# Output projection and FFN in one block, with output weights loaded during the attention heads

## The diff under test

The two last blocks become one. `h_fm` is allocated for the whole program and everything of the first two blocks that used to have memory of its own (`c_fm`, `kpe_lo`, `Qp`, the buffers of the latent block, keys, values and their weights) lies in it. GpSimd loads 14 of the 16 output weight pieces, cast to bf16 on the way, during heads 9 to 15 into the parts of it that are no longer read; two (12 and 15) follow when the heads have ended, and then the first six pieces of the FFN. The projection goes by units of 128 tokens by 512 columns through six banks (`P[u % 6]`). VectorE adds the input and takes `bn_stats` of each; ScalarE takes the root and applies the norm, with bias and scale, into `y_bf`. The tile is transposed two and two groups at a time through banks 6 and 7, within the matmuls of the next tile, and copied out by ScalarE and VectorE in turn; those of the last tile lie within the FFN's first gate and up. The input and the stored rows now go by SyncE's queue. The loops of the FFN are otherwise as they were. The rest of the diff is renamed memory and semaphores and the removal of `out_projection`, which is printed above.

```diff
+        free = T["spare"]
+        qbw = [free[:, i * QL:(i + 1) * QL] for i in range(NR)]
+        f0 = NR * QL
+        cosf = free[:, f0:f0 + S]
+        sinf = free[:, f0 + S:f0 + 2 * S]
...
+        kcos = Qp[0:64, 7 * S + 1024:8 * S].bitcast(F32)
...
+        free = T["spare"][:, 2 * D:]
+        kfm = [free[:, i * S:(i + 1) * S] for i in range(2)]
+        vt = [free[:, 2 * S + i * TC * 256:2 * S + (i + 1) * TC * 256] for i in range(2)]
...
+                def load_out(hv):
+                    gp.dma_start(out=T["h_fm"][:, hv * D:(hv + 1) * D], in_=io["ow_l"][hv]).then_inc(T["ow_in"], 16)
                 for r in range(ROWS):
                     diagonal(r)
+                    if r == 9 * TC + 4:
+                        gp.wait_ge(khi_in, 16)
+                        gp.wait_ge(score, seg0(9 * TC))
+                        for hv in (13, 14, 4):
+                            load_out(hv)
+                    if r > 9 * TC and r % TC == 8:
+                        h = r // TC - 1
+                        gp.wait_ge(score, seg0((h + 1) * TC))
+                        load_out(5 + h - 8)
+                    if r == TC * (H - 1) + 4:
+                        gp.wait_ge(kprod, H * NP)
+                        gp.wait_ge(vprod, H * 4)
+                        for hv in range(4):
+                            load_out(hv)
                     if r % TC == TC - 1 and r // TC + 3 < H:
                         load_weights(r // TC + 3)
-                gp.wait_ge(khi_in, 16)
+                gp.wait_ge(T["ow_in"], 16 * len(T["ow_early"]))
...
-def out_projection(nc, io, T, S):
+def output_and_ffn(nc, io, T, S, out_hbm):
...
+        ow = [h_fm[:, i * D:(i + 1) * D] for i in range(DC)]
+        c0 = DC * D
+        y = [h_fm[:, c0 + i * 2 * D:c0 + (i + 1) * 2 * D].bitcast(F32) for i in range(2)]
+        y_bf = [h_fm[:, c0 + 4 * D + i * D:c0 + 4 * D + (i + 1) * D] for i in range(2)]
+        xst = [x1p[:].bitcast(F32), dsb[:]]
...
+        order = [hv for hv in T["ow_early"]] + [hv for hv in range(DC) if hv not in T["ow_early"]]
+        late = [hv for hv in range(DC) if hv not in T["ow_early"]]
+        def turned_to(t, g):
+            return OX[:].rearrange("p (d t) -> p d t", t=S)[:, 4 * g:4 * g + 4, t * 128:(t + 1) * 128]
...
+                for hv in late:
+                    gp.dma_start(out=ow[hv], in_=io["ow_l"][hv]).then_inc(ow_late, 16)
...
+                for t in range(TC + 1):
+                    if t < TC:
+                        after(sp, y_sum, 4 * (t - 1))
+                        sp.dma_start(out=xst[t % 2], in_=io["x"][t * 128:(t + 1) * 128, :]).then_inc(x_in[t % 2], 16)
+                    if t > 0:
+                        sp.wait_ge(y_ok, t)
+                        sp.dma_start(out=x1_rows[(t - 1) * 128:t * 128, :],
+                                     in_=y_bf[(t - 1) % 2]).then_inc(x1_st[(t - 1) % 2], 16)
+                sp.wait_ge(y_sum, 4 * TC)
                 sp.dma_start(out=dsb[:], in_=io["downs_b"]).then_inc(scales, 16)
+                for par in range(2):
+                    sp.wait_ge(x1_st[par], 16 * (TC // 2))
...
+                def transposes(t, g):
+                    pe.wait_ge(y_ok, t + 1)
+                    m = 4 * t + g
+                    if m >= 2:
+                        pe.wait_ge(y_dve if g % 2 else y_act, m // 2)
+                    for i in range(4):
+                        mm = pe.matmul(P[6 + g % 2][:, i * 128:(i + 1) * 128],
+                                       y_bf[t % 2][:, (4 * g + i) * 128:(4 * g + i + 1) * 128], cI[:],
+                                       start=True, stop=True)
+                    mm.then_inc(y_turn, 1)
+                pe.wait_ge(T["ow_in"], 16 * len(T["ow_early"]))
+                for t in range(TC):
+                    for j in range(4):
+                        u = 4 * t + j
+                        after(pe, y_sum, u - 5)
+                        for i, hv in enumerate(order):
+                            if u == 0 and hv == late[0]:
+                                pe.wait_ge(ow_late, 16 * len(late))
+                            mm = pe.matmul(P[u % 6][:], OX[:, hv * S + t * 128:hv * S + (t + 1) * 128],
+                                           ow[hv][:, j * 512:(j + 1) * 512], start=(i == 0), stop=(i == DC - 1))
+                        mm.then_inc(y_mm, 1)
+                        if t > 0 and j in (1, 2):
+                            transposes(t - 1, 2 * j - 2)
+                            transposes(t - 1, 2 * j - 1)
+                pe.wait_ge(y_sum, 4 * TC)
...
+                            if k == 0:
+                                transposes(TC - 1, 2 * j)
+                                transposes(TC - 1, 2 * j + 1)
+                        if k == 0:
+                            pe.wait_ge(y_act, 2 * TC)
+                            pe.wait_ge(y_dve, 2 * TC)
...
+                def copy_turned(t, g):
+                    act.wait_ge(y_turn, 4 * t + g + 1)
+                    act.copy(turned_to(t, g), P[6][:].rearrange("p (a b) -> p a b", a=4)).then_inc(y_act, 1)
+                for t in range(TC):
+                    c = 2 * (t % 2)
+                    if t > 0:
+                        copy_turned(t - 1, 0)
+                        copy_turned(t - 1, 2)
+                    act.wait_ge(y_var, t + 1)
+                    act.activation(rs1[:, c:c + 1], rs1[:, c:c + 1], AF.Sqrt).then_inc(y_root, 1)
+                    act.wait_ge(y_nm, t + 1)
+                    if t >= 2:
+                        act.wait_ge(y_turn, 4 * (t - 1))
+                        act.wait_ge(x1_st[t % 2], 16 * (t // 2))
+                    act.activation(y_bf[t % 2], y[t % 2], AF.Identity, bias=rs1[:, c + 1:c + 2],
+                                   scale=rs1[:, c:c + 1]).then_inc(y_ok, 1)
...
+                def copy_turned(t, g):
+                    dve.wait_ge(y_turn, 4 * t + g + 1)
+                    dve.tensor_copy(turned_to(t, g), P[7][:].rearrange("p (a b) -> p a b", a=4)).then_inc(y_dve, 1)
+                for t in range(TC):
+                    b, c = t % 2, 2 * (t % 2)
+                    dve.wait_ge(x_in[b], 16 * (t // 2 + 1))
+                    after(dve, y_ok, t - 1)
+                    for j in range(4):
+                        u, cols = 4 * t + j, slice(j * 512, (j + 1) * 512)
+                        dve.wait_ge(y_mm, u + 1)
+                        dve.tensor_add(y[b][:, cols], P[u % 6][:], xst[b][:, cols]).then_inc(y_sum, 1)
+                        dve.wait_ge(y_sum, u + 1)
+                        dve.bn_stats(st1[:, b * 24 + j * 6:b * 24 + (j + 1) * 6], y[b][:, cols]).then_inc(y_stat, 1)
+                        if t > 0 and j in (1, 2):
+                            copy_turned(t - 1, 2 * j - 1)
+                    dve.wait_ge(y_stat, 4 * (t + 1))
+                    dve.bn_aggr(mv1[:, c:c + 2], st1[:, b * 24:(b + 1) * 24]).then_inc(y_mv, 1)
+                    dve.wait_ge(y_mv, t + 1)
+                    dve.tensor_scalar(rs1[:, c:c + 1], mv1[:, c + 1:c + 2], 1.0, EPS_LN,
+                                      op0=ALU.mult, op1=ALU.add).then_inc(y_var, 1)
+                    dve.wait_ge(y_root, t + 1)
+                    dve.reciprocal(rs1[:, c:c + 1], rs1[:, c:c + 1]).then_inc(y_rs, 1)
+                    dve.wait_ge(y_rs, t + 1)
+                    dve.scalar_tensor_tensor(rs1[:, c + 1:c + 2], mv1[:, c:c + 1], -1.0, rs1[:, c:c + 1],
+                                             op0=ALU.mult, op1=ALU.mult).then_inc(y_nm, 1)
+                copy_turned(TC - 1, 1)
...
-        with ExitStack() as phA:
-            T["c_fm"] = sb(phA, "c_fm", [128, LATC * S])
-            T["kpe_lo"] = sb(phA, "kpe_lo", [128, S])
-            T["Qp"] = sb(phA, "Qp", [128, 8 * S])
-            latent(nc, io, T, S)
-            attention(nc, io, T, S)
-        with ExitStack() as phO:
-            T["stage"] = [sb(phO, f"stage{i}", [128, 512], F32) for i in range(2)]
-            out_projection(nc, io, T, S)
-        ffn(nc, io, T, S, out_hbm)
+        T["ow_in"] = open_sems(nc, es, "ow_in")[0]
+        T["h_fm"] = h_fm = sb(es, "h_fm", [128, IC * S // 2])
+        T["c_fm"], T["kpe_lo"], T["Qp"] = h_fm[:, 0:4 * D], h_fm[:, 4 * D:5 * D], h_fm[:, 5 * D:13 * D]
+        T["spare"] = h_fm[:, 13 * D:]
+        T["ow_early"] = [13, 14, 4, 5, 6, 7, 8, 9, 10, 11, 0, 1, 2, 3]
+        latent(nc, io, T, S)
+        attention(nc, io, T, S)
+        output_and_ffn(nc, io, T, S, out_hbm)
```

More of the change, by code:

```diff
@@ L57, in latent @@
         xq = [Qp[:, x0 + i * 2048:x0 + (i + 1) * 2048] for i in range(NX)]
-        qbw = [sb(f"qbw{i}", [128, QL]) for i in range(NR)]
-        cosf = sb("cosf", [128, S])
-        sinf = sb("sinf", [128, S])
+        free = T["spare"]
[3 more added lines that the diff above has]
+        sinf = free[:, f0 + S:f0 + 2 * S]
         cRotT = sb("cRotT", [128, 128])
@@ L63, in latent @@
         ones = sb("ones32", [128, 128], F32)
-        rbc = sb("rbc", [128, S], F32)
```

(55 more changed lines are left out.)

## What the kernel has to compute

```python
x = L0_attn_hidden_states                       # (8, 2048, 2048) float32
x = _layernorm(x + _L0_attn_ref(x, ...))        # its last step: return attn @ o_w.T
x = _layernorm(x + _L0_ffn_ref(x, ...))

def _L0_attn_ref(...):
    q  = rmsnorm(x @ q_a_w.T) @ q_b_w.T         # 16 heads, 128 + 64 (rotary)
    kv = rmsnorm(ckv) @ kv_b_w.T                # 512 latents, 16 heads, 128 + 128
    probs = softmax(causal(q k^T * scale))
    return (probs @ v) @ o_w.T                  # 2048 x 2048

def _L0_ffn_ref(...):
    g = (x @ gate_w.T) * gate_s                 # 2048 -> 5632
    u = (x @ up_w.T) * up_s
    return ((silu(g) * u) @ down_w.T) * down_s

def _layernorm(x, eps=1e-5):
    return (x - mean(x)) / sqrt(var(x) + eps)
```

## Baseline

| stretch (core 7) | PE busy | DVE busy | ACT busy | granted PE clock | DMA GB/s |
|---|---|---|---|---|---|
| 1550 to 1600 us, first weights of the projection | 17.67 us of 50 | 8.53 | 10.45 | 0.57 | 209 |
| 1600 to 1650 us | 27.75 | 14.00 | 7.52 | 0.70 | 123 |
| 1850 to 1900 us, projection by token tiles | 38.05 | 18.81 | 4.59 | 0.86 | 64 |
| 1950 to 2000 us, its end | 26.92 | 20.99 | 4.59 | 0.78 | 40 |
| 2100 to 2150 us, FFN | 50.00 | 6.00 | 4.81 | 1.00 | 74 |

### Its profile

How to read it: one execution, slowest core, us unless ns; L and a number is a source line. 1 busy time by engine, 2 the same in 40 slices (tenths; PEclk the granted TensorE clock), 3 DMA queues, 4 the chain that set the end, 5 groups by cost and what they waited for, 6 DMA issues and landing times. The chain is left out here.

```text
span 3845.0 us, 49304 instructions; the slowest of 8 cores (3833.1 to 3845.0 us)
## 1 busy us (share of the span) xinstructions
PE 3376.5 (88%) x17144; PEld 1586.9 (41%) x17144; DVE 1241.7 (32%) x2147; ACT 888.0 (23%) x1700; POOL 356.6 (9%) x643
## 2 busy tenths in 40 slices
PE   7999987777777776377769999999999999999998
PEld 3444444444444443133324444444444444444443
DVE  2335446565565655133331111110212111110114
ACT  1220016566666655200000011110000111110001
POOL 1000001111111111000000000000000000000000
PEclk9999999999999999588879999999999999999999
DMA  9112210000000000611125444444666655454444
GB/s 162 32 21 35 37 29 3 7 7 5 7 3 7 5 3 1 196 66 66 66 76 100 77 77 77 77 76 76 117 133 142 121 121 99 88 99 77 88 87 138
DMA packets 87418, 259.77 MB, mean 68 GB/s; under 512 B 9168, under 2 KB 19536, under 8 KB 85008
## 3 DMA queue, kind: packets, MB, share of 16 engines
q0 software_dynamic: 55088, 195.68, 28.7%
q1 hardware_dynamic: 28640, 48.36, 3.9%
q10 hardware_dynamic: 3456, 12.58, 1.0%
HBM read 393.01 MB, written 33.55 MB: 111 GB/s over the span
## 5 line engine op out<-in xcount | busy, mean ns | idle before, releaser
L926 PE MATMUL pF<-OX,fw 128*128 128x512 bf16 x5632 | 1217.6, 379 | 9.6 <-DMA fw<-gate_l 9.6
L926 PEld LDWEIGHTS pF<-OX,fw 128*128 128x128 bf16 x5632 | 551.4, 98 | 675.3 <-issue 12.0
L943 PE MATMUL pF<-fw,h_fm 128*128 128x512 bf16 x2656 | 573.6, 379 | 0.0
L996 DVE SCALAR_TENSOR_TENSOR h_fm<-pF,ups_sb,sil 128x512 bf16<-128x512 f32 x176 | 132.0, 751 | 1070.8 <-PE pF L926 1069.3
L943 PEld LDWEIGHTS pF<-fw,h_fm 128*128 128x128 bf16 x2656 | 259.9, 98 | 313.4
L728 PE MATMUL pOP<-ow_bf,OX 128*128 128x512 bf16 x1024 | 274.6, 437 | 109.7 <-DVE ow_bf L768 63.1
L970 ACT ACTIVATE sil<-pF,gates_sb 128x512 f32<-128x512 f32 x176 | 120.8, 687 | 1061.9 <-PE pF L926 1061.5
L583 ACT ACTIVATE E<-pD,astat 128x1024 bf16<-128x1024 f32 (+7 forms) x384 | 335.7, 874 | 81.0 <-DVE astat L631 65.2
L519 PE MATMUL pM<-Dg,E 128*128 128x128 bf16 x2176 | 215.9, 230 | 113.8 <-ACT PT L571 52.9
L502 PE MATMUL pD<-kfm,OX 128*128 128x512 bf16 (+3 forms) x640 | 225.7, 353 | 84.9 <-ACT E L583 83.7
L628 DVE TENSOR_REDUCE astat<-pD 128x1 f32<-128x1024 f32 (+7 forms) x256 | 252.8, 987 | 91.2 <-PE pD L507 88.4
(11 more groups left out here) (125 smaller groups left out, 2104.2 us busy)
## 6 DMA issues: line engine op xcount, KB each, us to landing
fw<-gate_l POOLq DMA_DIRECT2D x88, 512.0 KB, 5.5
fw<-up_l POOLq DMA_DIRECT2D x88, 512.0 KB, 5.3
fw<-down_q POOLq DMA_DIRECT2D x88, 512.0 KB, 5.2
xst<-x POOLq DMA_DIRECT2D x16, 1024.0 KB, 6.4
qbw<-qb_t POOLq DMA_DIRECT2D x24, 384.0 KB, 4.5
Qp<-xq POOLq DMA_DIRECT2D x16, 512.0 KB, 14.1
stage<-ow_l SPq DMA_DIRECT2D x32, 256.0 KB, 4.6
stg_a<-ow_l ACTq DMA_DIRECT2D x16, 512.0 KB, 4.9
```

Source lines behind the costliest of these rows:

```text
L926: mm = pe.matmul(P[b][:], ring[n % R][:, d * 128:(d + 1) * 128], OX[:, d * S + c0:d * S + c0 + HT], start=(d == 0), stop=(d == DC - 1))
L943: mm = pe.matmul(P[tc][:], h_fm[:, ii * GT + tc * 128:ii * GT + (tc + 1) * 128], ring[n % R][:, i4 * 512:(i4 + 1) * 512], start=(ii == 0), ...
```

## A guess before measuring

TensorE was taken to bound the stretch from heads to FFN: 221 + 24 + 12 + 2 us make 259 instead of 474, 215 less; with 3 us given back in the heads, 3847.8 - 215 + 3 = 3636 us, range 3620 to 3658.

## Measured

Run time went down by 5.7%.

The changed kernel took 3629.78 and 3630.38 us; beside it the kernel before took 3845.69 to 3850.0 us. The ratio is 0.9434, 95% interval 0.9407 to 0.9462: 218 us less. Some executions of every kernel here but one had a lower granted clock on one die or both and took longer (the changed kernel 4098.74 and 4105.14 us, the kernel before 4210.14 us beside them), and every other time given here is of executions without that.

A forecast was written before the change was run, and what follows sets the result against it.

The forecast's parts named there:

- TensorE would run without a pause at full clock: Projection after the heads: 1024 matmuls at 0.216 us, 221 us in all; a clock staying low would give about 3680 us.
- The stretch from the last attention matmul to the first FFN matmul: Between heads and FFN: falls from 474 to 259 us, 215 us less.
- The transposes: In the projection's sixteen tiles: four transposing groups each at 0.38 us, 24 us in all.
- The start: Start of the projection: about 12 us added for the two late weights and the slow clock.
- The 3 us given back in the heads: In the heads: 3 us lost because GpSimd issues fourteen loads between its diagonals.
- The strongest way to the other side: Heads 9 to 15: loads hold GpSimd's diagonals over 15 us each, about 3860 us; chance of slower 0.02.
- 2 us for the last adds: End of the projection, before the first FFN matmul: 2 us added for the last adds.
- The clock: Projection tiles before: the excess of 16.54 over 13.8 us for 64 matmuls is the granted clock returning after pauses.
- The norm: Side chain of each projection tile: add, statistics, root and ScalarE pass make about 5 us; ready needed within 6.9 us.

## Afterwards

### Why the prediction was right, and where its sum was off

**The main cause.** The projection stage before was a chain: 64 matmuls, four groups of transposing matmuls of which three waited 0.94 us each for a copy out of their one bank, then 3.14 us for the add out of the only accumulator. Each tile of 128 tokens took 23.88 us; with six banks and the transposes within the next tile's matmuls it takes 14.70 us. With that old order put back into the changed kernel, and all else left, it took 3775 us instead of 3630: 145 of the 218 us gained. Its cycle was 23.92 us, although the new norm was in it. Banks and transposes were put back together; what each gave alone was not run.

**The size.** Forecast were 3636 us and 212 us less; measured 3630 and 218 less. The forecast held that TensorE would run without a pause at full clock, and it does: 50.00 us busy of 50 at a granted clock of 1.00, against 38.05 of 50 at 0.86 before. That the number came so close is in part luck. The stretch from the last attention matmul to the first FFN matmul was to fall from 474 to 259 us, 215 less; as means over the cores it fell from 468.5 to 250.2, 218.3 less. The 474 was read on one core and lies 5.6 us above the mean, the 259 is 8.8 us too much, and the two errors nearly cancel.

**The transposes: mis-sized.** The sum took 24 us for them, four groups of 0.38 us in 16 tiles. 0.38 is the time from a group's start to the end of its last matmul, which runs out while the next has begun. Eight transposing matmuls start at 1576.40 us and the next product at 1576.84: 0.055 us each, 0.9 a tile, 13 us in the 15 tiles that lie in the stretch. The Trainium skill, "TensorE: Matmul & The Clock Gate", "Part 2: What happens when you issue a matmul", has 55.6 ns measured for 128 columns from start to start at full clock, and a longer time for a single isolated matmul; the trace agrees, with 0.055 us from start to start and 0.38 us for a group of four, which is three such distances and some 0.22 us for the last. Matmuls that follow each other without a pause are to be summed by the distance between their starts. That is 11 us of the sum.

**The start: a little too small.** 12 us were added for the two weight pieces that come after the heads and for the clock below full. The first tile was done 29.0 us after the heads, 15.2 over its 13.8 us of matmuls: 1.2 us before the first matmul, 11.9 us of wait for those two pieces, and about 2 us more than 82 matmuls take at full clock.

**The 3 us given back in the heads: not seen.** The heads ended at 1532.9 us on average with the fourteen loads in them, at 1533.3 before, and at 1535.3 in a kernel without the loads. In kernels that have the loads that mean scatters from 1532.5 to 1535.6 us, so a cost below some 3 us would not show. The strongest way to the other side, loads that hold up GpSimd's part in the heads by over 15 us each, is ruled out by it.

**The early weights.** With all 16 pieces loaded after the heads, the changed kernel took 3680 us, 50 more, with one wait of 62.84 us. The second tile began 93.9 us after the heads before, 79.2 us there and 29.0 us in the changed kernel. So loading after the heads with one wait for all pieces costs 50 us, and by an estimate up to 15 of them are due to that wait, since the first tile's 16.3 us could not lie under the loads. The 14.7 us that are left against the kernel before are put down to the staging buffers and their casts by this comparison alone; they were not put back by themselves.

**The border to the FFN.** With the last tile transposed and the first FFN pieces asked for only after the projection, as before, it took 3646 us, 16 more. The forecast had no wait there but 2 us for the last adds, and 1.06 were measured. It counted the transposes of all 16 tiles in the stretch; those of the last tile lie in the FFN, where TensorE waits 1.34 us for their last copy, and the FFN with all that follows grew by 1.4 us.

**The clock.** The forecast read the 16.54 us of 64 matmuls as 13.8 plus the clock coming back after the pauses. That was right in substance. With the old order and extra matmuls that fill nearly all its pauses the kernel took 3748 us, 27 less than the 3775 of the old order alone. The pauses kept their length, the granted clock was 1.00 instead of 0.85 on all cores, and 64 matmuls took 13.97 instead of 16.3 us. That is about 29 of the 134.5 us that the stretch lost, and 105.5 are the pauses themselves. The Trainium skill, "TensorE: Matmul & The Clock Gate", section "What's actually happening", says that the throttled state is the default and activity releases it; the runs agree, with those two clocks.

**The norm.** The forecast set its chain at about 5 us, to be ready before TensorE asks for the tile. The two ends of the chain on VectorE and ScalarE in the changed kernel:

```profile
1584.47 0.69 DVE L975 TENSOR_TENSOR h_fm<-pF,dsb 128x512 f32<-128x512 f32 x1 [1.82 <-PE pF L852]
...
1587.50 2.10 ACT L932 ACTIVATE h_fm<-h_fm,rs 128x2048 bf16<-128x2048 f32 x1 [0.62 <-DVE rs L988]
```

It ran 5.1 us from the start of the last add to the end of the pass (1584.47 to 1589.60), and TensorE transposes the tile from 1591.10 us on, 6.6 us after that start. With the old norm inside the new overlap the tile was ready 8.1 us after the last add began, TensorE waited 1.52 us in each, and the kernel took 3666 us, 36 more. So `bn_stats` and ScalarE's pass matter only since the overlap has made their length matter; in the old order they gave nothing that shows (23.92 against 23.88 us a tile).

Undone one by one, the early loads (47.2 us of the stretch), the tile order (134.5) and the border (15.3) make 197 of the stretch's 218.3 us. Of the other 21.3 us the staging has 14.7 by the traces, which was not put back alone; the last 6.6 stay open.

### What to carry to other kernels

When a stage repeats load, product, norm and transpose in a line, look for each wait of TensorE that ends in an eviction, and give it another bank or put it under the next tile's matmuls. Then compare the length of the side chain with the time until TensorE asks for its result: below it the chain is free, above it every microsecond counts once a tile (here a chain of 5.1 us cost TensorE nothing, one of 8.1 us cost 1.7 us a tile). When short groups of matmuls alternate with short waits, look at the granted clock too, as it adds to the price of the waits. Loads into memory whose last reader is already known can go in while another engine sets the pace.

### What the hardware showed that was not expected

With the old order of the tiles, extra matmuls in the last pause alone did nothing for the kernel's time. On five of the eight cores they ran mostly at the lower clock (14 in 5.7 to 5.9 us from the third to fifth tile on, 0.41 each): it had fallen in the last of the four transposing groups, which had 0.93 us between them, and the product behind the extra matmuls was then at full clock (13.98 us). On the other three cores the cycles alternated: in one tile the extra matmuls took 3.19 us and the cycle 21.6, in the next about 4.8 and 22.7. Cores of one program can so differ by 31 us (3741.9 to 3773.4), and the slowest sets the time. Only with the gaps between the groups filled too did all cores keep the clock (1.00 on each).
